# A graph layer on one core: first loads, fill products, row stores and one late load moved to other places in their queues

### What is the reference?

```python
h = jnp.maximum(_layernorm(x, axis=-1), 0.0)
mask = (adj > 0).astype(x.dtype)
deg = jnp.sum(mask, axis=1, keepdims=True)
agg = mask @ h / jnp.maximum(deg, 1.0)
self_f = h @ W_self + b_self
nb_f = agg @ W_nb + b_nb
combined = jnp.concatenate([self_f, nb_f], axis=-1)
out = x + relu(combined @ W_comb + b_comb)
```

### What does the change do?

Five moves, none of which alters a value. (1) SyncE loads x of group 0 ahead of the weights of the fold of W_s. (2) TensorE runs three fill products and the column sums of |W_n| ahead of the fold of W_s, and ScalarE copies W_s out after it has normalised group 0. (3) The stores of `rows` 0 and 1 are issued by SyncE, between its loads, and no longer by ScalarE. (4) With that the loads of adj steps 1 and 3 come behind those stores in SyncE's order (step 1 no longer has a wait of its own on the moments). (5) GpSimd loads x of the last block after the output stores of block 1, and no longer ahead of the degree store of block 0, where it waited for `bias_ready`.

```diff
+FILL = 3
@@ SyncE
+            def store_rows(i, n):
+                sp.wait_ge(rows_ready, i + 1)
+                for k in range(4):
+                    sp.dma_start(rows_dram[i, 0:n, 32 * k:32 * (k + 1)],
+                                 rows[32 * k:32 * k + n, i, :]).then_inc(rows_stored[i], 16)
+
             for c in range(KC):
                 sp.dma_start(near[:, c].rearrange("p k n -> p (k n)"), w_near[c]).then_inc(near_landed[c], 16)
+            load_x(0)
             sp.dma_start(own_w, w_own).then_inc(own_landed, 16)
-            for g in range(6):
+            for g in range(1, 6):
                 load_x(g)
             load_turned(3)
             load_raw(0)
             load_x(6)
             load_x(7)
             load_turned(4)
-            sp.wait_ge(moments_ready, 5)
+            store_rows(0, 16)
             load_raw(1)
             load_turned(5)
             sp.wait_ge(moments_ready, 7)
             load_raw(2)
             load_turned(6)
-            sp.wait_ge(moments_ready, 8)
+            store_rows(1, 20)
             load_raw(3)
             load_turned(7)
@@ GpSimd
             pool.wait_ge(low_ready, GROUPS)
             pool.dma_start(x_out(0), x_t[:, :, :, x_cols(0)]).then_inc(xt_landed, 16)
-            pool.wait_ge(s_ready, 2 * GROUPS)
-            pool.wait_ge(bias_ready, 1)
-            pool.dma_start(x_last, x_t[:, :, :, x_cols(BLOCKS - 1)]).then_inc(xt_last_landed, 16)
             for b in range(BLOCKS - 1):
...
                     for k, (side, half) in enumerate(QUARTERS):
                         pool.wait_ge(out_ready, 4 * b + k + 1)
                         pool.dma_start(out[:, half, side, x_cols(b)], x_out(b)[:, half, side, :]).then_inc(stored, 16)
+                    if b == 1:
+                        pool.wait_ge(s_ready, 2 * GROUPS)
+                        pool.wait_ge(bias_ready, 1)
+                        pool.dma_start(x_last, x_t[:, :, :, x_cols(BLOCKS - 1)]).then_inc(xt_last_landed, 16)
                     pool.wait_ge(stored, 64 * (b + 1))
                     pool.dma_start(x_out(b + 1), x_t[:, :, :, x_cols(b + 1)]).then_inc(xt_landed, 16)
@@ ScalarE
             nc.scalar.copy(wn_first.rearrange("p c n -> p (c n)"), ps_wn[:, :]).then_inc(wn_first_ready, 1)
+            normalise(0)
             act.wait_ge(ws_folded, 1)
             nc.scalar.copy(ws.rearrange("p c n -> p (c n)"), ps_ws[:, :]).then_inc(ws_ready, 1)
-            normalise(0)
             normalise(1)
             take_s(0, 0)
             take_s(0, 1)
-            store_rows(0, 16)
             normalise(2)
...
             convert(0)
-            store_rows(1, 20)
             make_h(3)
@@ TensorE
             last.then_inc(wn_folded, 1)
+            for _ in range(FILL):
+                nc.tensor.matmul(ps_colsum[:, 0:P], ones[:], ones[:], start=True, stop=True)
+            pe.wait_ge(abs_ready, 1)
+            for c in range(KC):
+                last = nc.tensor.matmul(ps_colsum[:, 0:D], ones[:], abs_wn[:, c, :], start=(c == 0), stop=(c == KC - 1))
+            last.then_inc(colsum_ready, 1)
             pe.wait_ge(own_landed, 16)
             for c in range(KC):
                 last = fold(ws_t, wc_own, ps_ws, c)
             last.then_inc(ws_folded, 1)
-            pe.wait_ge(abs_ready, 1)
-            for c in range(KC):
-                last = nc.tensor.matmul(ps_colsum[:, 0:D], ones[:], abs_wn[:, c, :], start=(c == 0), stop=(c == KC - 1))
-            last.then_inc(colsum_ready, 1)
```

### Where does the old version spend its time?

The page is one execution under the profiler, slowest core; times in us unless marked ns, Lnnn a source line. Parts: engine busy times, 40 slices in busy tenths (PEclk is TensorE's granted clock), DMA queues, the critical chain, the costliest instruction groups (busy, mean ns, idle before and its releaser), DMA issues.

```text
span 287.8 us, 3889 instructions
## 1 busy us (share of the span) xinstructions
PE 269.1 (93%) x1444; PEld 159.4 (55%) x1444; DVE 237.6 (83%) x411; ACT 171.4 (60%) x139; POOL 44.6 (15%) x101
## 2 busy tenths in 40 slices
PE   8799989999999999905999999999999999999994
PEld 6567657568668744402444444444444444468883
DVE  0698987799599999009999989998897999799976
ACT  2607599566879765550556677655877557586130
POOL 1184875030000102000102000010100110110000
PEclk9999999999999999975999999999999999999998
DMA  6996699946573999996199999999999999994122
GB/s 210 412 392 230 187 414 338 378 125 248 179 292 125 359 422 395 311 376 259 34 391 359 385 426 399 394 412 396 383 391 426 397 399 397 403 371 195 39 94 88
DMA packets 16779, 89.42 MB, mean 311 GB/s; under 512 B 2424, under 2 KB 2936, under 8 KB 8568
## 3 DMA queue, kind: packets, MB, share of 16 engines
q1 hardware_dynamic: 12672, 76.55, 68.3%
q0 software_dynamic: 3744, 12.60, 12.4%
q10 hardware_dynamic: 344, 0.03, 0.1%
HBM read 84.94 MB, written 4.23 MB: 310 GB/s over the span
## 4 chain that ended last, share of the span: by engine, by line
PE 55%; DVE 23%; DMA 13%; issue 4%; ACT 2%; ACTq 1%; SPq 0%; POOL 0%; DVEq 0%; POOLq 0%
PE bank L1009 48%; DMA rd_dram<-rdeg 3%; DMA h_t<-rows_dram 3%; DMA h_t<-rd_dram 3%; PE bank L956 3%; DMA xs<-x_nat 2%; DVE xs L647 2%; DVE ops L703 2%; DMA rows_dram<-rows 2%; PE bank L971 2%; DVE xs L640 2%; DVE mask L712 1%; DVE mask L710 1%; DVE mask L714 1%; DVE mask L709 1%
## 5 line engine op out<-in xcount | busy, mean ns | idle before, releaser
L1009 PE MATMUL bank<-mask,ops 128*128 128x512 f16 (+1 forms) x896 | 172.8, 355 | 10.2 <-DVE mask L712 10.2
L530 ACT ACTIVATE mask<-raw,steep_bias 128x2048 f16<-128x2048 int32 x64 | 125.0, 1998 | 57.3 <-PE bank L1009 54.0
L1009 PEld LDWEIGHTS bank<-mask,ops 128*128 128x128 f16 x896 | 87.5, 98 | 93.8 <-DVE mask L712 10.7
L709 DVE TENSOR_TENSOR mask<-mask 128x1024 f16<-128x1024 f16 x32 | 21.9, 684 | 4.5 <-ACT mask L530 4.5
L988 PE MATMUL bank<-mask,ops 128*128 128x256 f16 x224 | 25.3, 273 | 0.0
L988 PEld LDWEIGHTS bank<-mask,ops 128*128 128x128 f16 x224 | 21.9, 98 | 5.3 <-issue 2.9
L714 DVE TENSOR_TENSOR mask<-mask 128x1024 f16<-128x1024 f16 x32 | 22.1, 692 | 1.1
L798 DVE SCALAR_TENSOR_TENSOR parts<-parts,unscale_col,h_t 128x512 f32<-128x512 f32 (+1 forms) x16 | 10.8, 678 | 14.6 <-DMA h_t<-rd_dram 14.6
L712 DVE TENSOR_TENSOR mask<-mask 128x1024 f16<-128x1024 f16 x32 | 21.9, 684 | 0.0
L710 DVE TENSOR_TENSOR mask<-mask 128x1024 f16<-128x1024 f16 x32 | 21.9, 684 | 0.0
L466 POOL DMA_DIRECT2D out<-parts x12 | 6.5, 546 | 84.2 <-DVE parts L816 84.2
(11 more groups left out here) (123 smaller groups left out, 218.1 us busy)
## 6 DMA issues: line engine op xcount, KB each, us to landing
raw<-adj_t SPq DMA_DIRECT2D x64, 1024.0 KB, 7.8
parts<-x_t POOLq DMA_DIRECT2D x3, 1024.0 KB, 7.9
raw<-x_nat SPq DMA_DIRECT2D x5, 512.0 KB, 10.1
xs<-x_turned SPq DMA_DIRECT2D x5, 512.0 KB, 10.6
out<-parts POOLq DMA_DIRECT2D x8, 256.0 KB, 6.9
xs<-x_nat SPq DMA_DIRECT2D x3, 512.0 KB, 7.7
h_t<-rows_dram POOLq DMA_DIRECT2D x3, 512.0 KB, 9.0
h_t<-rd_dram POOLq DMA_DIRECT2D x3, 512.0 KB, 8.7
```

The costliest lines, as they stand in the source:

```text
L530: nc.scalar.activation(mask[:, u % RING, A11:A22 + 1, s * COLS:(s + 1) * COLS], raw[:, step % RAWS, :].rearrange("p (q n) -> p q n", q=4), ...
L709: nc.vector.tensor_tensor(m[:, S1], m[:, A21], m[:, A22], ALU.add).then_inc(s1_ready, 1)
L1009: last = nc.tensor.matmul(product_out(b, p), ops[:, o, t, part, :], mask[:, u % RING, slot, left:left + WIDTHS[b]], start=(t == 0 and part ...
```

### How long did it take before?

| what | us or share |
|---|---|
| time, median of 3 runs (lowest, highest) | 289.26 (288.56, 289.92) |
| time of the profiled execution | 289.56 |
| its span | 287.8 |
| TensorE busy | 269.1 us, 93% |
| VectorE busy | 237.6 us, 83% |
| ScalarE busy | 171.4 us, 60% |
| mean granted TensorE clock | 0.979 |

### What was expected?

From 98 us on TensorE's products bound the kernel, but for one hole in block 1. Gains of 10.2 + 1.6 + 0.7 + 1.0 = 13.5 us off 289.3 gave 275.8; with 0.4 taken back, 276.2 us, range 273.8 to 279.5.

### Faster or slower?

Run time went down by 4.5%.

The changed kernel takes 276.60 us (median of 6, 274.87 to 277.43) against 289.22 us for the kernel before in the same comparison; the ratio is 0.9551, with a 95% interval of 0.9514 to 0.9588, so it is 4.5% or 13.0 us faster by the ratio (12.6 us by the two medians). The profiled execution has a span of 275.6 us, against 287.8.

A forecast was written before the change was run, and what follows sets the result against it.

The forecast's parts named there:

- the hole: Block 1, from 98 us on: TensorE idles 10.24 us for late sums; predicted to vanish, removing 10.24 us.
- The chain through four engines: Block 1: degree store issued at 112.23 us, VectorE idle 14.64 us, TensorE 10.24; after the change VectorE waits 1.3, TensorE none.
- The low clock behind the hole: Block 1, after TensorE's idle time: eight products took 3.37 us, so 1.6 us of low clock goes too.
- The start: Before block 1: 0.7 us from loading group 0's x earlier and 1.0 us from ScalarE without the row stores.
- the early x: Start: group 0's x passes 0.5 MB of weights, 1.3 us off a wait of 8.02; counted as 0.7 us.
- ScalarE's being rid of two row stores: Group 3: ScalarE comes sooner to its activation, for which TensorE idled 1.12 us; counted as 1.0 us.
- The 0.4 us taken back for busier DMA engines: Steady stretch: DMA engines, at 396 GB/s, lose the pause in which they filled raw tiles; costs 0.4 us.
- What would have made it slower: SyncE's queue: row stores land some 6 us later, hold up two groups, adj too slow: 291 us; chance slower 0.02.

### Why was the prediction right, and where a term was not?

**What made the kernel 13 us faster.** The main cause is one place in GpSimd's in-order queue. Before the change the load of the last block's x stood there ahead of the store of block 0's degrees, and itself waited for the bias, which VectorE only finishes at 110.9 us; the degrees had been ready since 98.8 us. Moving this load behind block 1's output stores, with nothing else changed, took the kernel from 290.7 to 277.8 us (ratio 0.9576, interval 0.9528 to 0.9625). Putting it back into the changed kernel gave 289.3 us on the same chip. From the first product of block 1 to the end of the span the kernel before took 190.28 us, and all five kernels without the hole took 178.34 to 178.41 us, whatever else differed: 11.87 us come from here.

**The chain through four engines was right.** The prediction had read it as: GpSimd issues the degree store late, VectorE waits 14.64 us for the broadcast, the sums of the next unit come late, TensorE stands still for 10.24 us. I expected TensorE's wait to vanish wholly, and it did. The degrees came sooner than I had put them: with the old durations, 9.78 us from the store's issue to the broadcast's and 7.55 us for the broadcast, they would have landed at 116.2 us, and VectorE would have waited 1.3 us. The store took 7.66 us, VectorE found the data there at 114.56 us, and it waited for nothing. Part of the 9.78 us had been the load itself, standing ahead of the store. The margin is thin: with the late load moved alone VectorE still waited 0.21 us there, which TensorE did not feel.

**The wait, more than the transfer.** With the wait for the bias alone put back into the changed kernel, and the 0.5 MB left late, the kernel took 285.1 us; from block 1 on it lost 8.96 us, of the 11.87. With the load right behind the broadcast of the degrees, so that its bytes move in the same stretch as before the change, it took 275.4 us, and from block 1 on it lost nothing. So the bytes of the load alone, in that stretch, don't make the hole; it is what stands behind the load in the order of one engine. What remains is the load's part while it was ahead: 2.9 us of the kernel before, and 4.3 us in the profiles with the same start (289.3 us with load and wait put back, 285.1 with the wait alone). The store after the load was waited for 9.03 and 9.82 us, and without it 6.34. The Trainium skill, DMA: Bandwidth & Descriptors, "Two DMAs through the same engine are not ordered", says that within one queue of one DMA engine descriptors start in order; by that a small store queued behind a big load starts after it, and these waits agree.

**The low clock behind the hole, 1.6 us, was right for this trace.** After the idle time eight products took 3.37 us in place of 1.73, with a granted clock of 0.50, that is 1.2 GHz, from 133 to 136 us, and of 1.00 from 136 us on. The span lost 11.87 us and TensorE's wait is 10.24 of them, which leaves 1.63. In the two other profiles with a hole the same remainder is 2.3 us (behind an idle time of 10.95 us) and 2.1 us (behind 6.83 us), so this price varies by more than its forecast let on. The Trainium skill, TensorE: Matmul & The Clock Gate, "Wait — 56ns, not 53.3ns?", gives 426.7 and 215.7 ns from start to start for 512 columns at the two levels; the trace agrees within 2% with 3.37 / 8 = 0.421 us and 48.37 / 224 = 0.216 us.

**The start, forecast at 1.7 us, was possible in sum and partly wrong in its terms.** With the late load put back, the other four moves alone gain 1.4 us (0.4 to 2.4); with the late load moved as well, the full change gains 0.7 us more than the late load alone (13.0 and 12.3), which the intervals can't tell from nothing. The prediction had given 0.7 us to the early x. In six profiles with the early x, the fill products and the earlier column sums the products of group 0's z began at 11.70 to 13.05 us, 12.38 in the mean, and in two without them at 13.43 and 13.65: 1.2 us for the three together. It had given 1.0 us to ScalarE's being rid of two row stores, because TensorE idled 1.12 us at group 3. That wait did go, and group 3's products came 1.5 us earlier relative to the start of group 0's. But the prediction took a removed wait at 37 us for a gain at the end, and nothing of it can be seen at block 1: from group 0's z to there the kernel with the two stores back on ScalarE took 83.62 us, and four profiles with them on SyncE 82.94 to 84.52. In the four TensorE waits later on, 0.3 to 1.9 us in all, for VectorE's scaling of s, and in two of them for ScalarE. One term was too small by about 0.5 us and the other too large by about 1.0; that their sum came near is luck.

**The 0.4 us taken back for busier DMA engines wasn't there.** From 110 to 140 us they now move 418 to 422 GB/s (404 later), and ScalarE waits for adj 6 times, 4.8 us in all, where it waited once, 1.5 us, before. With the load behind the broadcast it waits 9.8 us. None of it reaches TensorE: the rest of the span stays at 178.4 us. ScalarE converts a unit while TensorE multiplies the one two before it, so it has time in hand.

**What would have made it slower didn't come.** The prediction feared that the row stores, issued by SyncE between its big loads, would land some 6 us later. They landed sooner: from the issue of the first one until GpSimd reads it back it took 3.5 to 3.9 us in the five profiles with it on SyncE, where the load of adj step 1 comes behind it, and 6.5 to 6.8 us in the three with it on ScalarE.

What stays open is how the start's gain is split. Between profiles of the same start code the first product of block 1 moved from 95.19 to 97.19 us, more than any of these terms, and neither the early x nor the fill products were tried by themselves.

### What carries over to other kernels?

When an engine waits long for a small transfer, look at when its data was ready and when it was issued, and then at what stands ahead of it in the issuing engine's code: here a load whose data nobody needed for more than 150 us held a 2 KB store for 13 us, because it had a wait of its own. A wait removed early in a stretch may come back later in it: here TensorE's wait of 1.3 us for the fourth of eight groups went, waits of 0.3 to 1.9 us on other engines came behind it, and nothing was left at the next block. And where executions of the same code differ by 2 us at the start, compare the rest of the span from one common instruction: it agreed within 0.07 us over five kernels here, while their starts did not.

### What did the runs show of the hardware that I had not expected?

- The same idle time may or may not cost clock. With TensorE busy for 2.80 of the 4.00 us from 9 to 13 us, the granted clock stayed at 1.00 from 13 to 16 us in the kernel before, and was 0.66 and then 0.77 in the next two stretches of the kernel with the late load alone, whose start is the same; its 16 products of group 0's z took 5.38 us and not 3.80. None of the six profiles with the three fill products showed this; TensorE was busy 3.37 of those 4.00 us in the changed kernel. That the fills are the reason isn't shown: one of two profiles without them kept its clock too.
- Four small stores of 1.5 KB each, issued by ScalarE, took 1.54 to 2.79 us of its queue. Here are the issues in the changed kernel and in the one with the load behind the broadcast, whose code is the same up to there:

```profile
52.16 2.73 ACTq L520 DMA_DIRECT2D rows_dram<-rows  x4
```

```profile
51.16 1.73 ACTq L520 DMA_DIRECT2D rows_dram<-rows  x4
```

  In the chain of the first, one issue alone is 1.38 us, and ScalarE's next row has 1.71 us of issue ahead of it. Of the four profiles with the changed start, the two with the long issues (2.73 and 2.79 us) took 84.5 and 84.4 us from group 0's z to block 1, and the two with 1.73 us took 83.2 and 82.9; with the store on SyncE's queue it was 82.5. The issue of a DMA is thus time of the engine that does it.
- A store of 2 KB took 7.1 to 8.0 us from its issue to the issue of the broadcast that waits for it, while the DMA engines were at a share of 1.0, and 9.8 and 10.6 us in the two kernels with the 0.5 MB load ahead of it.
- A granted clock that falls behind a stop of TensorE doesn't cost more the longer the stop: 1.6 us behind 10.24 us of idle time, 2.3 behind 10.95 and 2.1 behind 6.83.
